# Products placed in the attention's waits, norms evicted in four parts from four banks, and GpSimd's adds and fills moved

## What was changed

The edits fall into these groups:

- Norms: each tile's two transposes go to banks of their own (four banks for a norm), and ScalarE and VectorE evict each tile as soon as it is there. The bottleneck's shift and power are made tile by tile.
- GpSimd: the first block's key fill waits until both tiles are normalised, as do the zeroing of the later block's relative positions and its key fill. The bias adds of both hidden layers and of the bottleneck go to VectorE, behind its eviction.
- Attention: the first turned relative positions come between the two halves of the value product; the border values' product comes ahead of the second pair's scores; their copies go from ScalarE to VectorE; unit 12's transposed probabilities are copied by VectorE and unit 13's by ScalarE; one of the second tile's projection products comes after the first tile's last.
- Hidden layer: the second products of the last three parts are made tile by tile; other PSUM banks for the hidden parts.
- The first block's query, key and value weights come in three transfers, the values' behind the relative positions.
- Fewer idle-operand products in five places (a `keep_warm(n)` is n products, each shown as two matrix instructions).

```diff
-SAVED_BY_VECTOR = range(1, UNITS, 2)
+SAVED_BY_VECTOR = (1, 3, 5, 7, 9, 11, 12, 15)
...
+            def rstd_pool(self, pool, t):
+                pool.wait_ge(self.std_done, t + 1)
+                nc.gpsimd.tensor_tensor(self.rstd[:, t:t + 1], self.std[:, t:t + 1], exponent[:, 0:1], ALU.pow
+                                        ).then_inc(self.rstd_done, 1)
...
+            def turned(self, t, c):
+                return ps[0:CH, self.banks[2 * t + c], 0:128]
...
             def save_act(self, act):
-                act.wait_ge(ln_transposed, self.base + TILES)
-                nc.scalar.activation(xnT[0:CH, 0, :], ps[0:CH, self.banks[0], 0:TOK], ACT.Identity,
-                                     scale=vector(self.gain, 0), bias=vector(self.bias, 0)).then_inc(ln_saved[0], 1)
+                for t in range(TILES):
+                    act.wait_ge(ln_transposed, self.base + t + 1)
+                    nc.scalar.activation(xnT[0:CH, 0, 128 * t:128 * t + 128], self.turned(t, 0), ACT.Identity,
+                                         scale=vector(self.gain, 0), bias=vector(self.bias, 0)).then_inc(ln_saved[0], 1)
...
-            N1 = Norm(L + "_ln1", 0 if first else 3, EPS[L], L + "_ln1_g", L + "_ln1_b", (6, 7))
-            N2 = Norm(L + "_ln2", 1 if first else 4, EPS[L], L + "_ln2_g", L + "_ln2_b", (0, 1))
+            N1 = Norm(L + "_ln1", 0 if first else 3, EPS[L], L + "_ln1_g", L + "_ln1_b", (0, 1, 2, 3))
+            N2 = Norm(L + "_ln2", 1 if first else 4, EPS[L], L + "_ln2_g", L + "_ln2_b", (0, 1, 4, 5))
...
-            P_BANKS, H_BANKS, Y_BANKS, IDLE_BANKS = (2, 3), (1, 2, 3), (4, 5), (6, 2)
+            P_BANKS, H_BANKS, Y_BANKS, IDLE_BANKS = (2, 3), (1, 6, 7), (4, 5), (6, 6)
...
                                               start=k == 0, stop=k == 1, skip_group_check=True)
+                    if t == 0:
+                        turned(pe, 0)
                 mm.then_inc(v_product, 1)
-                turned(pe, 0)
...
                 scores(pe, 0)
                 turned(pe, 1)
+                border_values_pe(pe)
                 scores(pe, 1)
-                border_values_pe(pe)
...
                 pe.wait_ge(corner_saved, 1)
-                projection(pe, 1, range(2))
+                projection(pe, 1, range(1))
...
                 projection(pe, 0, [QUADS - 1]).then_inc(proj_done, 1)
+                projection(pe, 1, [QUADS - 2])
                 pe.wait_ge(corner_saved, 2)
                 projection(pe, 1, [QUADS - 1]).then_inc(proj_done, 1)
-                keep_warm(8, IDLE_BANKS[0])
+                keep_warm(7, IDLE_BANKS[0])
...
-                keep_warm(3, IDLE_BANKS[1])
+                keep_warm(2, IDLE_BANKS[1])
...
-                            second_product(f - 2, t)
-
-                for t in range(TILES):
-                    for f in (FT - 2, FT - 1):
+                            if f < FT - 1:
+                                second_product(f - 2, t)
+
+                for t in range(TILES):
+                    for f in range(FT - 3, FT):
...
                     queries_dve(dve, n)
+                border_values_dve(dve)
                 maxima_dve(dve, 2)
...
+                save_pt(nc.vector.tensor_copy, dve, UNITS - 4)
                 save_outputs_dve(dve, 0)
-                save_pt(nc.vector.tensor_copy, dve, UNITS - 3)
+                save_outputs_dve(dve, 1)
                 invert_dve(dve, 2)
-                save_outputs_dve(dve, 1)
...
                 N2.save_dve(dve)
+                dve.wait_ge(along_loaded[1], 16)
+                for t in range(TILES):
+                    nc.vector.tensor_tensor(x_res[:, t, :], x_res[:, t, :], out_bias, ALU.add).then_inc(biased, 1)
...
-                    if u == 3:
-                        border_values_act(act)
                     if u >= 3 and u % 2:
-                        save_pt(nc.scalar.copy, act, u - 3)
+                        save_pt(nc.scalar.copy, act, u - 3 if u < UNITS - 1 else u - 2)
...
-                keep_warm(10, IDLE_BANK)
+                keep_warm(7, IDLE_BANK)
                 for t in range(TILES):
                     N.transposes_pe(pe, t)
-                keep_warm(4, IDLE_BANK)
+                keep_warm(2, IDLE_BANK)
...
-                keep_warm(5, IDLE_BANK)
+                keep_warm(4, IDLE_BANK)
                 pe.wait_ge(gated, 1)
...
-                keep_warm(3, IDLE_BANK)
+                keep_warm(1, IDLE_BANK)
                 pe.wait_ge(y_before, TILES)
...
-                load(A0, "qkv")
+                load(A0, "q")
+                load(A0, "k")
                 sp.wait_ge(A0["rel_pos_zeroed"], 2)
                 load(A0, "rel")
+                load(A0, "v")
...
                 pool.wait_ge(start_loaded, 16)
+                A0["N1"].wait_normalised(pool, TILES - 1)
                 A0["fill_keys_pool"](pool)
...
-                A0["norm2_pool"](pool)
+                A0["N2"].wait_normalised(pool, TILES - 1)
...
                 B["pool"](pool)
+                B["N"].wait_normalised(pool, TILES - 1)
                 A3["fill_keys_pool"](pool)
```

More of the change, by code:

```diff
@@ L157, in build @@
         ps = ctx.enter_context(nc.psum_tensor("ps", [128, 8, 512], F32))
-        epsilon_set, exponent_set = sem("epsilon_set"), sem("exponent_set")
+        powers_set = sem("exponent_and_epsilon_set")
         x_loaded = [sem(f"x_loaded_{t}") for t in range(TILES)]
@@ L233, in rstd_dve, with shifted_dve @@
                 nc.vector.reciprocal(self.rstd[:, t:t + 1], self.std[:, t:t + 1]).then_inc(self.rstd_done, 1)
-            def shifted_dve(self, dve):
-                dve.wait_ge(ln_moments_done, self.base + TILES)
-                nc.vector.tensor_scalar(self.std[:, :], self.moments[:, :, 1], self.eps, None, ALU.add
+            def shifted_dve(self, dve, t):
+                dve.wait_ge(ln_moments_done, self.base + t + 1)
+                nc.vector.tensor_scalar(self.std[:, t:t + 1], self.moments[:, t, 1:2], self.eps, None, ALU.add
                                         ).then_inc(self.std_done, 1)
[L240 to L243, removed]
+            def rstd_pool(self, pool, t):
+                pool.wait_ge(self.std_done, t + 1)
+                nc.gpsimd.tensor_tensor(self.rstd[:, t:t + 1], self.std[:, t:t + 1], exponent[:, 0:1], ALU.pow
+                                        ).then_inc(self.rstd_done, 1)
             def normalise_dve(self, dve, t):
@@ L257, in save_act @@
             def save_act(self, act):
-                act.wait_ge(ln_transposed, self.base + TILES)
-                nc.scalar.activation(xnT[0:CH, 0, :], ps[0:CH, self.banks[0], 0:TOK], ACT.Identity,
-                                     scale=vector(self.gain, 0), bias=vector(self.bias, 0)).then_inc(ln_saved[0], 1)
+                for t in range(TILES):
+                    act.wait_ge(ln_transposed, self.base + t + 1)
+                    nc.scalar.activation(xnT[0:CH, 0, 128 * t:128 * t + 128], self.turned(t, 0), ACT.Identity,
+                                         scale=vector(self.gain, 0), bias=vector(self.bias, 0)).then_inc(ln_saved[0], 1)
             def save_dve(self, dve):
-                dve.wait_ge(ln_transposed, self.base + TILES)
-                nc.vector.tensor_scalar(xnT[0:CH, 1, :], ps[0:CH, self.banks[1], 0:TOK], vector(self.gain, 1),
-                                        vector(self.bias, 1), ALU.mult, ALU.add).then_inc(ln_saved[1], 1)
+                for t in range(TILES):
+                    dve.wait_ge(ln_transposed, self.base + t + 1)
+                    nc.vector.tensor_scalar(xnT[0:CH, 1, 128 * t:128 * t + 128], self.turned(t, 1), vector(self.gain, 1),
+                                            vector(self.bias, 1), ALU.mult, ALU.add).then_inc(ln_saved[1], 1)
             def wait_saved(self, eng):
                 for s in ln_saved:
-                    eng.wait_ge(s, self.number + 1)
+                    eng.wait_ge(s, TILES * (self.number + 1))
             def wait_normalised(self, eng, t):
@@ L284, in attention_block @@
             k_bias = constants(L + "_k_b")
-            qkv_loaded = sem(L + "_qkv_weights_loaded")
+            q_loaded, k_loaded, v_loaded = [sem(f"{L}_{part}_weights_loaded") for part in ("query", "key", "value")
+                                            ] if first else [sem(L + "_qkv_weights_loaded")] * 3
             rel_loaded = sem(L + "_relative_positions_loaded")
@@ L290, in attention_block, with qkv_part @@
             mlp_loaded = sem(L + "_mlp_weights_loaded")
-            qkv_loads = [(w_qkv[0:CH, :, :], a[f"{L}_qkv"][0:C].rearrange("(k p) n -> p k n", p=CH)),
-                         (w_qkv[CH:CH + 1, 0, :], a[f"{L}_qkv"][C:C + 1])]
+            def qkv_part(at, n):
+                return (w_qkv[0:CH, :, at:at + n], a[f"{L}_qkv"][0:C, at:at + n].rearrange("(k p) n -> p k n", p=CH))
+            q_loads = [qkv_part(0, 256), (w_qkv[CH:CH + 1, 0, :], a[f"{L}_qkv"][C:C + 1])]
```

(59 more changed lines are left out.)

23 lines of the change are left out of this document (7 added, 16 removed).

## The program it belongs to

```python
# attention block (first and fourth layer; 12 heads of 16, windows of 14x14, image padded to 28x28)
y = ln(x) * g + b                                  # then padded, cut into 4 windows of 196 tokens
q, k, v = split(y @ qkv_w + qkv_b)
attn = (q * 16**-0.5) @ k.T + rel_h[..., :, None] + rel_w[..., None, :]   # rel_h, rel_w: q times relative positions
out = softmax(attn) @ v
x = x + (out @ proj_w + proj_b)                    # windows put back, cropped to 16x16
x = x + gelu(ln2(x) @ mlp_w1 + mlp_b1) @ mlp_w2 + mlp_b2                  # 192 -> 768 -> 192

# bottleneck (second layer)
hid = ln(x) @ W1 + b1                              # 192 -> 12
x = x + ((hid * sigmoid(1.702 * hid)) @ W2 + b2)   # 12 -> 192

# third layer: 2D real Fourier transform, two block-diagonal complex products
# (relu after the first, softshrink after the second), inverse transform, added to x
```

## The kernel as it stood

| | us |
|---|---|
| median of 3 runs | 134.47 (134.34 to 136.24) |
| the profiled execution, its own time | 134.51 |
| its span on the slowest core | 132.7 (all cores 131.9 to 132.7) |
| TensorE busy | 119.0 (90%) |
| ScalarE busy | 75.1 (57%) |
| VectorE busy | 66.0 (50%) |
| GpSimd busy | 39.8 (30%) |
| all idle-operand products (154) | 21.9 |
| first norm, second normalising pass, at 6.11 us | 1.11 |
| first block's second norm, second normalising pass, at 47.00 us | 0.75 |
| GpSimd's bias add beside it, at 47.05 us | 0.59 |

### Profiler output for the unedited kernel

How to read it: one execution, slowest core, us unless ns; L and a number is a source line. 1 busy time by engine, 2 the same in 40 slices (tenths; PEclk the granted TensorE clock), 3 DMA queues, 4 the chain that set the end, 5 groups by cost and what they waited for, 6 DMA issues and landing times.

```text
span 132.7 us, 3441 instructions; the slowest of 8 cores (131.9 to 132.7 us)
## 1 busy us (share of the span) xinstructions
PE 119.0 (90%) x1356; PEld 98.7 (74%) x1356; DVE 66.0 (50%) x172; ACT 75.1 (57%) x235; POOL 39.8 (30%) x95
## 2 busy tenths in 40 slices
PE   6869977879989979998999999988879997998992
PEld 6758965656668959996778898877656675877991
DVE  4871346958784650053302481425786976472002
ACT  4165814999982555351527018654499987437420
POOL 8890072116141079008800002420012542012000
PEclk9999999999999999999999999999999999999999
DMA  4757496000049960129800000000000000000001
GB/s 85 179 96 141 91 224 155 3 7 0 0 64 151 226 140 18 32 28 245 193 0 5 0 0 0 5 0 0 0 2 5 0 5 0 5 2 0 5 0 59
DMA packets 5860, 7.21 MB, mean 54 GB/s; under 512 B 658, under 2 KB 4498, under 8 KB 5844
## 3 DMA queue, kind: packets, MB, share of 16 engines
q1 hardware_dynamic: 5700, 6.89, 24.6%
q10 hardware_dynamic: 144, 0.10, 0.2%
HBM read 6.79 MB, written 0.20 MB: 53 GB/s over the span
## 4 chain that ended last, share of the span: by engine, by line
PE 69%; DVE 13%; ACT 10%; issue 3%; DMA 2%; POOL 1%; ACTq 0%; POOLq 0%
PE ps L682 8%; ACT probs L915 7%; PE ps L550 6%; PE ps L190 6%; PE ps L488 6%; PE ps L440 6%; PE ps L675 5%; PE ps L513 5%; DVE x_n L247 4%; PE ps L575 4%; PE ps L610 3%; PE ps L453 3%; PE ps L462 2%; PE ps L530 2%; DVE L_ln_stats L221 2%
## 5 line engine op out<-in xcount | busy, mean ns | idle before, releaser
L915 ACT ACTIVATE probs<-ps,neg_max 112x196 f32<-112x196 f32 (+1 forms) x64 | 26.7, 453 | 9.1 <-DVE neg_max L752 9.1
L190 PE MATMUL ps<-idle_operand 128*128 128x128 f32 x154 | 21.9, 295 | 1.0 <-DVE idle_operand L1237 1.0
L190 PEld LDWEIGHTS ps<-idle_operand 128*128 128x128 f32 x154 | 20.5, 209 | 1.7 <-DVE idle_operand L1237 1.0
L752 DVE TENSOR_REDUCE neg_max<-ps 112x2 f32<-112x392 f32 (+1 forms) x32 | 16.9, 560 | 6.2 <-PE ps L513 4.0
L550 PE MATMUL ps<-constants_and_vectors,probs 112*98 112x112 f32 (+1 forms) x128 | 16.3, 267 | 2.4 <-ACT probsT L363 2.4
L550 PEld LDWEIGHTS ps<-constants_and_vectors,probs 112*98 112x98 f32 (+1 forms) x128 | 12.2, 127 | 6.4 <-issue 3.5
L915 ACT ACTIVATION_READ_ACCUMULATOR probs<-ps,neg_max 112x1 f32 (+1 forms) x64 | 15.0, 235 | 0.0
L513 PE MATMUL ps<-k_pair,q_pair 64*112 64x196 f32 x96 | 11.1, 347 | 2.7 <-DVE q_pair L714 2.7
L200 ACT ACT_TABLE_LOAD x9 | 11.5, 1283 | 1.3 <-PEq L1315 1.2
L682 PE MATMUL ps<-xnT,L_w 96*128 96x256 f32 x48 | 11.8, 382 | 0.0
L363 DVE COPY probsT<-ps 98x448 f32<-98x448 f32 (+1 forms) x16 | 10.2, 636 | 2.9 <-PE ps L550 2.9
(11 more groups left out here) (112 smaller groups left out, 191.7 us busy)
## 6 DMA issues: line engine op xcount, KB each, us to landing
L_w<-in_L_conv_mlp_w SPq DMA_DIRECT2D x4, 576.0 KB, 9.0
L_w_qkv<-in_L_qkv SPq DMA_DIRECT2D x2, 528.0 KB
k_pair<-in_key_onehot SPq DMA_DIRECT2D x6, 98.0 KB, 2.6
L_w_proj<-in_L_proj SPq DMA_DIRECT2D x2, 288.0 KB, 6.7
L_rel_pos<-in_L_rel_pos SPq DMA_DIRECT2D x16, 24.5 KB, 2.8
vectors_along_channels<-in_along SPq DMA_DIRECT2D x1, 384.0 KB, 5.7
dft<-in_dft SPq DMA_DIRECT2D x1, 288.0 KB, 7.0
idft<-in_idft SPq DMA_DIRECT2D x1, 288.0 KB, 8.1
```

Source lines behind the costliest of these rows:

```text
L190: nc.tensor.matmul(ps[:, bank, 0:128], idle[:, :], idle[:, :], start=True, stop=True)
L752: nc.vector.tensor_reduce(neg_max[0:rows, u % RING, :], S[s_bank(u)][0:rows, :, :], AXX, ALU.max, negate=True).then_inc(max_done, 1)
L915: ex = nc.scalar.activation(probs[0:rows, u % RING, t, :], S[s_bank(u)][0:rows, t, :], ACT.Exp, bias=neg_max[0:rows, u % RING, t:t + 1], a ...
```

## Timing with the edit

New time over old: 0.9514, so faster.

| | before | changed |
|---|---|---|
| median, us | 134.50 (4 runs) | 130.31 (4 runs, 128.21 to 132.91) |
| ratio of undisturbed runs | 1 | 0.9514, 95% interval 0.9381 to 0.9647 |
| profiled execution, us | 134.51 | 128.21 |
| its span on the slowest core, us | 132.7 | 126.3 |
| TensorE / VectorE / ScalarE / GpSimd busy, us | 119.0 / 66.0 / 75.1 / 39.8 | 117.6 / 69.2 / 74.9 / 37.0 |

The ratio rests on the changed kernel's two undisturbed runs, 128.21 and 128.47 us; in the other two, single cores had a mean granted TensorE clock of 0.974 to 0.987 and ended at 128.2 to 131.1 us, which lifts the median. 134.5 us times 0.9514 is 128.0 us, so the kernel is 4.9% faster.

What follows compares the result with a forecast made beforehand. TensorE, busy 90% of the span, carries 69% of the chain of waits, partly covering other engines' work. Savings 1.2 + 4.8 + 2.0 = 8.0 us, less 1.5, give 134.5 - 6.5 = 128.0 us, between 125.5 and 131.3.

Steps and rivals of the forecast that it cites:

- The attention, 4.8 us in two blocks: Both attention blocks: filled query waits, moved copies, a moved projection product and a shorter second norm save 2.4 us a block.
- half of the value product and the border values' product: Attention: placed in TensorE's four waits for the queries, 2.7 us in all, they save 0.6 us for each block.
- The border values' copies off ScalarE: Attention: three copies, 0.8 us, leave ScalarE's chain; counted as 0.6 us a block.
- Unit 12's copy on VectorE: Attention: the 0.48 us copy of transposed probabilities no longer holds up the next transposes; 0.4 us a block.
- The second norm's last pass and its shorter eviction: Second norm: second pass without GpSimd's bias add, 0.75 to 0.38 us, and last eviction half as wide; 0.5 us a block.
- The first norm, 1.6 less 0.4 us: Kernel start: key fill behind both normalising passes saves about 1.6 us; one more transfer issued first may give back 0.4.
- Outside the attention, 2.0 us for the hidden layers' ends and the bottleneck: Between the blocks: second products by tile 0.3, earlier power 0.7, fewer idle-operand products and shorter evictions about 1.0 us.
- The power by tile: Between the blocks: GpSimd's power, 0.74 us for both tiles, starts a tile earlier and saves 0.7 us.
- Making the last second products tile by tile: Between the blocks: the last three second products made by tile save 0.3 us.
- The third piece: Between the blocks: fewer idle-operand products before the bottleneck's and Fourier products, with shorter evictions, save about 1.0 us.
- The discount of 1.5 us: Taken off the 8.0 us sum for hidden waits coming next, mainly in the attention, where ScalarE's exponentials stay.
- The way to a slower kernel, a fallen clock in the hidden layers: Fewer idle-operand products drop TensorE's clock, doubling some 10 us of products: about 138 us; slower given 0.03.

## Afterwards

### Why the prediction was right, and which step failed

The main cause of the gain is the new order in the attention: it fills TensorE's four waits for the queries (2.7 us), takes the border values' copies off ScalarE, and lets VectorE make unit 12's copy. With that order alone put back the span went from 126.3 to 129.4 us, 3.1 of the 6.4 us that the span fell. GpSimd's work beside VectorE, put back alone, cost 1.2 us; the idle-operand products about 0.6; evicting each norm whole, from two banks, 0.6. Together 5.5 us, if such single costs may be added. The rest, 0.9 us, was not tried: the projection's order, the last second products by tile, the power by tile, the weights in three transfers, and two fills of a row of ones on VectorE, which the full change moves to the kernel's start; 0.27 us of it is the input, which landed late on the slowest core of the kernel before.

- **The attention, 4.8 us in two blocks: right in sum, with one piece misjudged.** The two traces give 2.18 and 2.51 us. By piece and block: half of the value product and the border values' product, placed where TensorE waits for the queries, were taken at 0.6 us together. The value product gave all of that: with it alone put back, the first scores came 0.57 and 0.64 us later. The border values' copies off ScalarE were taken at 0.6; put back alone they cost 0.7. Unit 12's copy on VectorE was taken at 0.4; the difference of two runs gives 0.35. The projection product moved behind the one that VectorE waits for was taken at 0.3; no run put it back, and in the traces the piece of the chain from the projection to the first add falls from 1.68 and 1.94 us to 1.57. The second norm's last pass and its shorter eviction were taken at 0.5; the hidden layer started 0.37 us later with the bias add back on GpSimd, and 0.2 later with the norm evicted whole. These pieces came at about full price because each stood where TensorE waited for exactly that engine, and TensorE found needed work right behind.
- **The piece of the order that was misjudged.** The border values' product was counted with the value product, as filling a wait. It gained nothing by that: with the copies on ScalarE the stretch from the first to the fifth pair's scores takes 10.11 us with the product in its new place and 10.06 in its old one. With VectorE making the copies ahead of its maxima it is a condition: the run with both products back and the copies on VectorE took 134.98 us, as long as the kernel before, since VectorE's third maximum started 2.1 us later and TensorE's granted clock fell to its lower level in one or both blocks of nearly every core. With the copies back on ScalarE as well, the same two products in their old places left the kernel at 130.47 us. So this product's new place and the copies' new engine are one change, and their worth can't be added up from two single runs.
- **The first norm, 1.6 less 0.4 us: 1.05 us.** Of the 1.05 us, 0.27 is the input landing earlier on the core shown, and perhaps 0.1 belongs to VectorE's two fills of a row of ones, which are now made at the start: before, they held its eviction back until 7.91 us, when ScalarE's had begun at 7.80. The two passes fell from 1.27 and 1.11 to 0.38 us each, as foretold, and the second was done at 5.26 us. TensorE then went on with the idle-operand products of the start until 5.9 us. What the prediction missed is that such products stand in order in the stream: once what they cover is shorter, they are the wait. Two other cores of the same execution show it: there the same products were done at 5.57 and 5.64 us, and the first query product started at 6.75 and 6.82 us instead of 7.50. Behind it the next limit showed, the key constants' transfer, for which TensorE then waited 0.7 and 0.5 us on those two cores and 0.2 us on the slowest; the chain of waits now runs over SyncE's issues to 11.4 us and that transfer to 16.25 us. Its first issue moved from 7.78 to 9.06 us, so the extra transfer issued ahead did cost, though at this place and not at the relative positions.
- **Outside the attention, 2.0 us for the hidden layers' ends and the bottleneck: 0.8 us. This is the step that failed.** The power by tile was taken at 0.7 us because it would start a tile earlier. The first tile's does, at 55.53 us, but the second tile's is the one on the chain, and it takes 0.62 us for 128x1 where both tiles took 0.73 for 128x2: splitting an instruction whose time hardly depends on its size saves 0.1 us. Making the last second products tile by tile was taken at 0.3; the first tile's last add came only 0.11 us earlier, since TensorE now has two products instead of three to make before it needs the last hidden part, and the second block's last add came 0.22 us later. The third piece, fewer idle-operand products and shorter evictions, was taken at 1.0 us and gave nearly all of the 0.8: put back, the one cost 0.6 us, the other 0.2 at the bottleneck.
- **The discount of 1.5 us: right in size, wrong in place.** It was put on the attention, where ScalarE's exponentials stay; the attention kept 4.7 of 4.8 us. The sections outside it lost 1.2. The total agreed because a loss that was foreseen somewhere else had about the same size, and that is luck.
- **The way to a slower kernel, a fallen clock in the hidden layers: not seen in the trace.** With 24 matrix instructions fewer, the granted clock of the profiled execution is full in all 40 slices. Three cores in other executions of the changed kernel have a mean granted clock of 0.974 to 0.987; no trace shows where theirs fell, so that stays open.

Why GpSimd slowed the passes: beside its key fill, VectorE's 128x192 pass from SBUF to SBUF took 1.11 to 1.27 us against 0.38, and its 96x128 eviction from PSUM 0.39, no more than elsewhere (0.40 to 0.41). On four of the eight cores of the kernel before, the first pass began at least 0.1 us before the fill and took 0.38 us; only the second was slow there. The Trainium skill, page "SBUF — State Buffer", section "Who interferes with whom", says that VectorE and GpSimd share one pair of SBUF ports, that a `tensor_scalar` in a two-port mode and a GpSimd instruction exclude one another for a whole instruction, and that a VectorE instruction with two SBUF inputs contends only with a GpSimd instruction that reads SBUF. This case's traces agree. For the last of these they have the bias adds, two of them in each line (timeline of the changed kernel; beside the first GpSimd only sets memory, beside the second it copies):

```profile
44.72 2.75 POOL L377 MEMSET L_rel_pos<- 128x1568 f32 x2 [6.55 <-DVE x_n L246]
...
45.50 0.61 DVE L872 TENSOR_TENSOR x_res<-x_res,vectors_along_channels 128x192 f32<-128x192 f32 x2
...
57.70 3.87 POOL L386 COPY k_pair<-constants_and_vectors 32x1176 f32<-32x1176 f32 x4 [0.48 <-DVE x_n L246]
...
58.48 1.82 DVE L1017 TENSOR_TENSOR x_res<-x_res,vectors_along_channels 128x192 f32<-128x192 f32 x2
```

The change moved the bottleneck's adds onto VectorE and put the key fill beside them, where they take three times as long. They end at 60.30 us; ScalarE hands over what VectorE needs next at 60.26 us, so here it cost almost nothing.

### What to carry to other kernels

Price a move by the wait that it fills and by what waits for it afterwards: needed work put into a wait, and copies taken off the engine that TensorE waits for, came back at about full price, 3.1 us here, but a product that becomes the condition of another engine's next step has to move together with that step. When the work that idle-operand products cover gets shorter, look at them too, the ones at the start included; shortening those was not tried here, and the two cores on which they ended earlier finished only 0.3 and 0.5 us before the slowest, as a transfer was the next wait. Split an instruction for overlap only when its time falls with its size: the power took 0.62 us for half of what took 0.73.

### What the runs showed of the hardware

A wait inside dense work can cost twice: its own length, and the clock behind it. With the border values' product late, TensorE waited 1.92 us in each block, and after it had taken up work again the granted clock fell to its lower level (0.50 of full speed, 1.2 GHz), where the fifth pair's scores and the third pair's transposes took 1.56 and 1.63 us instead of 0.90 each. It is not certain to fall: three cores with the same two waits fell behind one of them only. The changed kernel has a wait of 1.27 us at the same place, and its clock stayed full in the profiled execution.

How near that is, one core of the execution with the idle-operand products back shows. There the transfer of the first vector along the channels landed late, and the chain of waits reads:

```profile
12.01 7.74 DMA vectors_along_channels<-in_along
...
19.87 1.22 POOL v_win L395 x4
...
22.32 0.58 DVE neg_max L758
...
24.80 1.65 PE ps L520 x8
```

VectorE's border copies wait for GpSimd's value fill, and that for the transfer; TensorE waited 2.8 us, and from 25 to 28 us its granted clock was 0.50. That core ended at 129.1 us, the one beside it at 127.0. Moving the copies to VectorE tied its third maximum, and the exponentials behind it, to a transfer that they did not depend on before: until then ScalarE made these copies behind the fourth unit's exponentials.
